# Beginning the last matmul stage of a fused attention and feed-forward layer inside the stage before it

**Profile.** How to read it: one execution, slowest core, us unless ns; L and a number is a source line. 1 busy time by engine, 2 the same in 40 slices (tenths; PEclk the granted TensorE clock), 3 DMA queues, 4 the chain that set the end, 5 groups by cost and what they waited for, 6 DMA issues and landing times.

```text
span 4109.6 us, 56715 instructions; the slowest of 8 cores (4084.3 to 4109.6 us)
## 1 busy us (share of the span) xinstructions
PE 3627.0 (88%) x17088; PEld 1631.9 (40%) x17088; DVE 1982.2 (48%) x3806; ACT 1218.5 (30%) x2178; POOL 178.6 (4%) x332
## 2 busy tenths in 40 slices
PE   1578888888886899999999999999995999999998
PEld 1233333333332344444444444444442444444444
DVE  4446556555655566666666666666660212011211
ACT  3345555555556222222222232222220000000000
POOL 0000000000000000000000000000000001000000
PEclk9799999999999999999999999999997999999999
DMA  5112122112211655555555555555548858995664
GB/s 155 39 24 39 29 37 45 32 30 39 39 31 33 121 116 124 124 128 134 134 134 116 124 116 122 126 131 134 134 108 279 279 207 278 270 291 209 241 220 149
DMA packets 209795, 526.07 MB, mean 128 GB/s; under 512 B 13408, under 2 KB 142432, under 8 KB 181344
## 3 DMA queue, kind: packets, MB, share of 16 engines
q0 software_dynamic: 45184, 167.79, 22.2%
q1 hardware_dynamic: 154816, 295.72, 21.9%
q10 hardware_dynamic: 9504, 58.92, 4.4%
HBM read 507.71 MB, written 148.90 MB: 160 GB/s over the span
## 4 chain that ended last, share of the span: by engine, by line
PE 70%; DVE 12%; issue 7%; DMA 7%; ACT 3%; DVEq 0%; ACTq 0%; SPq 0%; POOL 0%; POOLq 0%
PE ps_o L749 23%; PE ps_b L653 13%; PE ps_c L653 7%; PE ps_a L653 6%; PE bank_b L507 5%; PE bank_a L507 4%; DMA w_scr<-w2xy 4%; PE bank_c L507 3%; PE bank_o L626 3%; DVE us L1017 2%; PE bank_s L603 2%; DMA ust<-us_scr 2%; PE ps_h L676 1%; PE bank_t L584 1%; DVE hid L1014 1%
## 5 line engine op out<-in xcount | busy, mean ns | idle before, releaser
L749 PE MATMUL ps_o<-w2st,ust 128*128 128x512 f16 x4224 | 916.3, 380 | 41.4 <-DMA ust<-us_scr 41.4
L749 PEld LDWEIGHTS ps_o<-w2st,ust 128*128 128x128 bf16 x4224 | 414.0, 98 | 543.0 <-issue 47.2
L1154 ACT ACTIVATE attn<-bank_s,rk 128x512 bf16<-128x512 f32 (+3 forms) x640 | 396.8, 622 | 388.7 <-PE bank_s L603 246.1
L653 PE MATMUL ps_a<-x,wa 128*128 128x512 f16 x2048 | 486.6, 381 | 24.1 <-DMA wb<-w 24.1
L795 DVE SCALAR_TENSOR_TENSOR cacc<-ps_o,cacc 128x512 f32<-128x512 f32 x192 | 125.3, 687 | 690.4 <-PE ps_o L749 690.2
L927 DVE TENSOR_TENSOR zs<-zs,attn 128x512 bf16<-128x512 bf16 (+3 forms) x640 | 244.6, 382 | 143.2 <-ACT attn L1154 78.7
L653 PEld LDWEIGHTS ps_a<-x,wa 128*128 128x128 f16 x2048 | 198.3, 98 | 263.3 <-issue 31.2
L1290 ACT ACTIVATE w2xy<-ps_h 128x512 f16<-128x512 f32 x256 | 151.5, 599 | 314.5 <-PE ps_h L676 193.2
L653 PE MATMUL ps_b<-s2x,tw 128*128 128x512 f16 x1024 | 242.3, 379 | 0.0
L653 PE MATMUL ps_b<-x,wb 128*128 128x512 f16 x1024 | 242.0, 379 | 0.0
L653 PE MATMUL ps_c<-s1x,tw 128*128 128x512 f16 x1024 | 241.9, 379 | 0.0
(11 more groups left out here) (115 smaller groups left out, 4084.7 us busy)
## 6 DMA issues: line engine op xcount, KB each, us to landing
ust<-us_scr SPq DMA_DIRECT2D x112, 1024.0 KB, 12.2
us_scr<-us SPq DMA_DIRECT2D x64, 896.0 KB, 6.8
w2st<-w_scr ACTq DMA_DIRECT2D x56, 1024.0 KB, 11.2
w_scr<-w2t SPq DMA_DIRECT2D x64, 640.0 KB, 4.5
wa<-w POOLq DMA_DIRECT2D x64, 512.0 KB, 11.8
wb<-w POOLq DMA_DIRECT2D x64, 512.0 KB, 15.7
w2in<-w2p POOLq DMA_DIRECT2D x64, 512.0 KB, 6.5
ust<-so_scr SPq DMA_DIRECT2D x28, 1024.0 KB, 8.2
```

What stands on the lines that cost most here:

```text
L653: mm = e.matmul(bank[:], lhs[:, dc * 128:(dc + 1) * 128], xop(x, dc, c), start=(start and dc == 0), stop=(stop and dc == 7), skip_group_ch ...
L749: m = e.matmul(ps_o[tt][:], ust[wr][:, o:o + 128], rhs[:, j * 512:(j + 1) * 512], start=(kb == 0 and j == 0), stop=(kb == KB - 1 and j == 7))
L1154: e.activation(attn[g % 5][:, off:512], bank_s[g % 2][:, off:512], AF.Square, scale=rk[h % 2][:, j:j + 1]).then_inc(ac_g.h, ac_g.up(("sq", ...
```

**Timings so far.**

| what | value |
|---|---|
| time, median of 3 runs | 4107.45 us (lowest 4102.59) |
| the profiled execution's own time | 4111.16 us |
| span of its slowest core (of 4084.3 to 4109.6) | 4109.6 us |
| TensorE busy | 3627.0 us (88%) |
| VectorE busy | 1982.2 us (48%) |
| ScalarE busy | 1218.5 us (30%) |
| DMA, mean over the span | 128 GB/s |
| matmuls of the last stage (L749), x4224 | 916.3 us busy, 41.4 us of idle before them |

**Computes.**

```python
xn = _layernorm(x, axis=-1)                      # x: (8, 2048, 2048) float32
x = x + attn(xn) + ffn(xn)

def attn(h):                                     # 16 heads of 128
    q, k, v = h @ Wq.T, h @ Wk.T, h @ Wv.T       # Wq, Wk, Wv, Wo: (2048, 2048)
    q, k = feature_map(q), feature_map(k)        # layer norm of x * gamma + beta, per head
    a = tril(einsum('bqhd,bkhd->bhqk', q * 128 ** -0.5, k) ** 2)
    o = einsum('bhqk,bkhd->bqhd', a, v) / (a.sum(-1)[..., None] + 1e-5)
    return o @ Wo.T

def ffn(h):                                      # W1, W3: (8192, 2048), W2: (2048, 8192)
    hidden = silu(h @ W1.T) * (h @ W3.T)
    hidden = fwht(hidden)                        # Walsh-Hadamard over the 8192, / sqrt(8192)
    return hidden @ W2.T
```

**Change tried.** The buffers of the last stage are allocated in another order, as are the weight buffers of gate and up, so that the first blocks and accumulators of the last stage lie over parts that are read for the last time early. SyncE loads `ust` 0 in step 62 (counted from 0), and in step 63, after the W2 sums are stored, `ust` 1 and 2 and `w2st` 0 and 1, each after a wait for the matmul group that reads what lies beneath for the last time; these are issued ahead of the store of hidden sums of step 62. GpSimd loads `cacc` 0 and 3 before it waits in `ffn_ended`. TensorE no longer waits in `ffn_ended`: tiles 0 and 1 of block 0 are put before the last two Hadamard products, tile 2 between them, and each PSUM bank has its own wait (`bank_free`). All other loads of the last stage still come after `ffn_ended`. The work of each engine is the same in sum.

```diff
@@ -224,8 +224,12 @@
 
     fc = ExitStack()
     fsb, fps = alloc(fc)
-    wfa = [[fsb(f"wa_{m}{i}", [128, 2048], F16) for i in range(2)] for m in range(2)]
-    wfb = [[fsb(f"wb_{m}{i}", [128, 2048], F16) for i in range(2)] for m in range(2)]
+    wfa, wfb = [[None, None], [None, None]], [[None, None], [None, None]]
+    for i in range(2):
+        for m in range(2):
+            wfa[m][i] = fsb(f"wa_{m}{i}", [128, 2048], F16)
+        for m in range(2):
+            wfb[m][i] = fsb(f"wb_{m}{i}", [128, 2048], F16)
     tw1 = [fsb(f"tw1_{m}", [128, 1024], F16) for m in range(2)]
     tw2 = [fsb(f"tw2_{m}", [128, 1024], F16) for m in range(2)]
     tw4 = [fsb(f"tw4_{m}", [128, 1024], F16) for m in range(2)]
@@ -248,9 +252,30 @@
 
     bc = ExitStack()
     bsb, bps = alloc(bc)
-    cacc = [bsb(f"cacc_{i}", [128, 8 * 512], F32) for i in range(4)]
-    ust = [bsb(f"ust_{i}", [128, 2 * 8 * 512], BF16) for i in range(NR)]
-    w2st = [bsb(f"w2st_{i}", [128, 8 * 512], F16) for i in range(NR)]
+
+    ust, w2st, cacc = [None] * NR, [None] * NR, [None] * 4
+
+    def ust_alloc(i):
+        ust[i] = bsb(f"ust_{i}", [128, 2 * 8 * 512], BF16)
+
+    def w2st_alloc(i):
+        w2st[i] = bsb(f"w2st_{i}", [128, 8 * 512], F16)
+
+    def cacc_alloc(i):
+        cacc[i] = bsb(f"cacc_{i}", [128, 8 * 512], F32)
+
+    ust_alloc(1)
+    w2st_alloc(0)
+    w2st_alloc(1)
+    cacc_alloc(0)
+    ust_alloc(3)
+    cacc_alloc(3)
+    ust_alloc(2)
+    cacc_alloc(2)
+    ust_alloc(0)
+    w2st_alloc(2)
+    w2st_alloc(3)
+    cacc_alloc(1)
     wor = [[bsb(f"wor_{kh}{n}", [128, 8 * 512], F16) for n in range(2)] for kh in range(2)]
     ps_o = [bps(f"ps_o_{i}") for i in range(8)]
     bc.close()
@@ -349,11 +374,13 @@
                 e.dma_start(out=w2in[:], in_=w2p_d[u, q]).then_inc(
                     q_w2in.h, q_w2in.up(2 * u + q))
 
+        e.wait_ge(pe_f.h, pe_f.at(("P7", 1, NU - 1, 1)))
+        load_acc(e, 0, 0)
+        e.wait_ge(pe_f.h, pe_f.at(("P5", 1, NU - 1, 1)))
+        load_acc(e, 0, 3)
         ffn_ended(e)
         load_wo(e, 0, 0, 0)
         load_wo(e, 0, 1, 1)
-        load_acc(e, 0, 0)
-        load_acc(e, 0, 3)
         load_acc(e, 0, 2)
         load_wo(e, 0, 0, 1)
         load_acc(e, 0, 1)
@@ -415,11 +442,25 @@
                 e.dma_start(out=w2_out[u, c][:, 5:7, :],
                             in_=w2xy[:, 1024:2048].rearrange("p (i d) -> p i d", i=2)).then_inc(
                     q_w2o.h, q_w2o.up(k))
+                if k == 2 * NU - 1:
+                    e.wait_ge(pe_f.h, pe_f.at(("P1", 1, NU - 1, 1)))
+                    load_us_block(e, 1)
+                    e.wait_ge(pe_f.h, pe_f.at(("P6", 1, NU - 1, 1)))
+                    load_us_block(e, 2)
+                    e.wait_ge(pe_f.h, pe_f.at(("P2", 1, NU - 1, 1)))
+                    load_w2_block(e, 0)
+                    load_w2_block(e, 1)
                 if k > 0:
                     store_us(e, k - 1)
+                if k == 2 * NU - 2:
+                    e.wait_ge(pe_f.h, pe_f.at(("P3", 1, NU - 2, 1)))
+                    for i in range(2):
+                        e.wait_ge(q_us[i].h, q_us[i].at((NU - 3, i)))
+                    e.wait_ge(q_w2o.h, q_w2o.at(2 * NU - 4))
+                    load_us_block(e, 0)
         store_us(e, 2 * NU - 1)
         ffn_ended(e)
-        for w in range(14 * KB):
+        for w in range(3, 14 * KB):
             load_us_block(e, w)
 
     def store_us(e, k):
@@ -460,7 +501,6 @@
         tensor_attn(e)
         groups_ended(e)
         tensor_ffn(e)
-        ffn_ended(e)
         tensor_down(e)
 
     def st_read(e, key):
@@ -721,39 +761,64 @@
                     e.wait_ge(dv_f.h, dv_f.at(("c22", m, k)))
                     group(ps_c[m], B[m][:, 1024:2048], "s4", c, False, True, ("P3", m, u, c))
                 had(k, 1)
+        for tt in range(2):
+            down_tile(e, 0, tt)
         had(2 * NU - 1, 2)
+        down_tile(e, 0, 2)
         had(2 * NU - 1, 3)
         pe_f.seen["last"] = pe_f.n
 
-    def tensor_down(e):
-        for w in range(14 * KB):
-            wr, kb = w % NR, w % KB
-            q, n = divmod(w // KB, 7)
+    def bank_free(e, w, tt):
+
+        if w:
+            qb, n = divmod(w // KB - 1, 7)
+            e.wait_ge(dv_b.h, dv_b.at((qb, n, tt, len(PRODUCTS[n][1]) - 1)))
+            return
+        k = 2 * NU - 1
+        if tt == 0:
+            e.wait_ge(ac_f.h, ac_f.at(("silu", 0, k)))
+        elif tt == 1:
+            e.wait_ge(dv_f.h, dv_f.at(("hid", 0, k)))
+        elif tt < 6:
+            e.wait_ge(dv_f.h, dv_f.at(("c21" if tt < 4 else "c12", tt % 2, k)))
+        else:
+            e.wait_ge(dv_f.h, dv_f.at(("us6" if tt == 6 else "us7", k)))
+
+    def down_tile(e, w, tt):
+
+        wr, kb = w % NR, w % KB
+        q, n = divmod(w // KB, 7)
+        c, tl = divmod(tt, 4)
+        rhs = w2st[wr]
+        if kb == KB - 1 and len(WO_SUMS[n]) == 1:
+            kh, nn = WO_SUMS[n][0]
+            rhs = wor[kh][nn]
+        if tt == 0:
             e.wait_ge(q_bu[wr].h, q_bu[wr].at(w))
-            rhs = w2st[wr]
             if kb < KB - 1:
                 e.wait_ge(q_bw[wr].h, q_bw[wr].at(w))
             elif len(WO_SUMS[n]) == 1:
-                kh, nn = WO_SUMS[n][0]
-                rhs = wor[kh][nn]
                 e.wait_ge(q_wor[kh][nn].h, q_wor[kh][nn].at(q))
             else:
                 e.wait_ge(dv_b.h, dv_b.at(("wo", q, n)))
+        if kb == 0:
+            bank_free(e, w, tt)
+        for j in range(8):
+            o = c * 4096 + j * 512 + tl * 128
+            m = e.matmul(ps_o[tt][:], ust[wr][:, o:o + 128], rhs[:, j * 512:(j + 1) * 512],
+                         start=(kb == 0 and j == 0), stop=(kb == KB - 1 and j == 7))
+        if kb == KB - 1:
+            m.then_inc(pe_b.h, pe_b.up(("tile", q, n, tt)))
+            if tt == 7:
+                pe_b.seen[("blk", w)] = pe_b.n
+        elif tt == 7:
+            m.then_inc(pe_b.h, pe_b.up(("blk", w)))
+
+    def tensor_down(e):
+        for w in range(14 * KB):
             for tt in range(8):
-                c, tl = divmod(tt, 4)
-                if kb == 0 and w:
-                    qb, nb_ = divmod(w // KB - 1, 7)
-                    e.wait_ge(dv_b.h, dv_b.at((qb, nb_, tt, len(PRODUCTS[nb_][1]) - 1)))
-                for j in range(8):
-                    o = c * 4096 + j * 512 + tl * 128
-                    m = e.matmul(ps_o[tt][:], ust[wr][:, o:o + 128], rhs[:, j * 512:(j + 1) * 512],
-                                 start=(kb == 0 and j == 0), stop=(kb == KB - 1 and j == 7))
-                if kb == KB - 1:
-                    m.then_inc(pe_b.h, pe_b.up(("tile", q, n, tt)))
-            if kb == KB - 1:
-                pe_b.seen[("blk", w)] = pe_b.n
-            else:
-                m.then_inc(pe_b.h, pe_b.up(("blk", w)))
+                if w or tt > 2:
+                    down_tile(e, w, tt)
 
 
     def vector_program(e):
@@ -1104,7 +1169,7 @@
         groups_ended(e)
         scalar_ffn(e)
         ffn_ended(e)
-        for w in range(14 * KB):
+        for w in range(2, 14 * KB):
             if w % KB < KB - 1:
                 load_w2_block(e, w)
```

**Estimate beforehand.** The prediction took the kernel to be bound by loads at the passage: TensorE starts 23 us earlier, less 3 us of new load waits, so 20 us off 4107 gives 4087 us, with a range of 4072 to 4105.

**After the run.** Run time stayed within half a per cent, down by 0.39%.

The median fell from 4106.77 to 4089.90 us, with a ratio of 0.9961 (95% interval 0.9947 to 0.9976): 16 us off, somewhere between 10 and 22. The medians are of six executions each; the ratio leaves out one of each kernel that was far slower than the rest (4747.91 and 4362.69 us). The forecast was 4087 us.

The account below looks back on a forecast made before the run.

Parts of the forecast that it names:

- The bound of the passage: Between gate and up and the last stage: loads bind, not matmuls; all 39 us of idle set the end.
- Landing 25 us after issue: Start of the last stage: 9.9 MB at 250 to 346 GB/s take 28 to 40 us; `w2st` 0 lands at 3103.
- Issue of `w2st` 0: In step 63 on SyncE: issued after the W2 store, near 3078 us, behind 4 MB of `ust` 1 and 2.
- What is given back: In the last stage: later loads are asked for only near 3125 us, costing 3 us of new waits.
- The feared outcome: Last stage: `w2st` 0 lands no earlier than 3120, late `ffn_ended` starves blocks 2 to 4 by 20 us more; 4120 us.
- TensorE's part: Before the last two Hadamard products: tiles 0 and 1 go first, so `ffn_ended` comes near 3125 in place of 3094.

**Why the prediction was right, and where its terms were off.**

The kernel was forecast at 4087 us and measured 4089.9, from 4106.8. **The main cause is that the first loads of the last stage are issued while gate and up still runs, so that block 0 is complete sooner.** Block 0 is `ust` 0 (2 MB) and `w2st` 0 (1 MB). With every one of those loads put back behind the wait for all of gate and up, the last two Hadamard products back ahead of block 0, and TensorE's separate waits for the PSUM banks and the layout kept, the ratio to the kernel before was 1.0006 and the idle stretch was 39.7 us again, as before (39.3); with the early loads it is 24.4 us.

Why block 0 took 31 us before shows in the DMA queues of that kernel from 3094 to 3126 us (q0 GpSimd's, q10 ScalarE's, q1 SyncE's: packets, MB, share of the 16 engines' time):

```profile
q0 software_dynamic: 305, 2.17, 38.2%
q10 hardware_dynamic: 441, 3.22, 32.2%
q1 hardware_dynamic: 316, 2.33, 23.8%
```

All three were given their loads within 0.5 us, and while all three were busy they took turns (212, 217 and 215 packets from 3102 to 3122 us). The last that TensorE waited for was `ust` 0, and 7.72 MB moved until SyncE's queue had brought these 2 MB. After the change `ust` 0 has landed before, and what is waited for is `w2st` 0.

- **The bound of the passage: right.** The passage is the stretch from the end of gate and up to the last matmul of the kernel. The prediction took all of TensorE's idle time at its start to be waiting for loads, and on the path that sets the end. From the end of gate and up to the first matmul of the last stage the slowest core took 43.2 us before (3125.89 less 3082.66) and 24.7 after (3102.05 less 3077.32). These 18.5 us reach the end nearly whole: up to the last matmul the same cores are 18.3 us apart (1015.8 and 997.5).
- **Landing 25 us after issue: right in size, for partly other reasons.** It was 25.25 us. The estimate spread 9.9 MB evenly over the time. In fact 86% of the bytes from 3070 to 3082 us (3.28 of 3.81 MB) were accumulators, while the W2 store at the head of SyncE's queue took 14.8 us to land; with the accumulator loads put back behind the wait it took 3.8 us and `w2st` 0 landed after 14.6. The Trainium skill, in "DMA: Bandwidth & Descriptors", section "Queues, rings and completion order", says that each DMA engine takes turns between queues packet by packet. The trace agrees, by the packets that the profile counts: from 3076 to 3084 us, where both queues were busy, it has 568 of GpSimd's against 595 of SyncE's, but 2.20 MB against 0.61. That points to the size of the packets as what divided the bytes; no run varied it. Another part is that the store's first packets came only after 3075 us, some 4.5 us after its issue.
- **Issue of `w2st` 0: mis-sized.** The prediction put it 2 us after the W2 store's issue; it was 6.0 us (3070.52 to 3076.56), since SyncE spent 4.3 us on issuing the four halves of `ust` 1 and 2 and 1.1 us on the store ahead of them. That is the 4 us by which the start came later than forecast: 18.5 us gained in place of 23.
- **What is given back: right in kind, less in size.** Three us of new load waits were allowed; the trace has 2.7 us (1.7 for the fifth block, 1.0 for a hidden block). The prediction let the kernel before run without a hole once it had started; it had one of 2.1 us, at 3627 us, which the new one doesn't have, so the net cost on the slowest core is 0.6. The wait for all of gate and up ended 40 us after its last matmul group, where 42 was forecast. The feared outcome, blocks 2 to 4 starved by 20 us, stayed away.
- **TensorE's part: not priced, and it matters.** The prediction named the tiles ahead of the last two Hadamard products only as a cost. With the early loads kept, and TensorE alone doing these products first and then waiting for all of gate and up, the ratio was 0.9977 in place of 0.9961, and the passage was 7.7 us longer (1005.2 against 997.5), because the early loads push the landing of the last store from 5.3 to 29.2 us after its issue. So of the 18.3 us, 10.6 come from the early loads alone and 7.7 from letting TensorE start without those products and the store that the loads delay.
- **The accumulators: a trade.** Their early loads make the start later, yet with these loads alone put back behind the wait the kernel stood at a ratio of 0.9967 to the kernel before, no better than the whole change: the hole fell to 12.6 us and TensorE waited 13.1 us for full banks some 70 us later.
- **The order in SyncE's queue: not weighed.** With `w2st` 0 issued ahead of `ust` 1 and 2 the hole fell to 12.9 us, later load waits rose from 2.7 to 7.1 us, and the mean passage was 4.3 us shorter than after the change (992.1 against 996.4).

The span of the profiled core fell by 23.7 us. About 5.3 of that is gate and up ending sooner on that core (3082.66 and 3077.32), which also differs by that much between cores of one run, and isn't put down to the change.

What stays open: whether the gains on the two parts of the remaining hole, the slow W2 store and the place of `w2st` 0 in the queue, would add if both were removed. That wasn't tried.

**What to carry to other kernels.**

When a stage boundary is bound by loads, issue the first loads over buffers that die early, and look at what shares their queue: here a small-packet store at its head, slowed by large loads from another queue, and loads ahead of the one that is needed first both pushed the landing. Moving a load earlier also moves a store later; an engine that waits for "everything ended" then pays for it, so give it the waits that it needs and no others. Moving bytes out of a full stretch of the DMA engines mostly moved the wait here: judge by the sum of the waits, not by the first hole.

**What the runs showed of the hardware.**

- A store of 640 KB in 1 KB packets landed after 3.8 us when its queue ran alone and after 14.8 us beside 4 MB of loads from another queue in 3.9 KB packets. While both were busy (3076 to 3084 us) the queues shared by packets, 568 to 595, and not by bytes, 2.20 to 0.61 MB. Before the change three busy queues with packets of about 8 KB did the same: from 3102 to 3122 us they had 212, 217 and 215 packets, and 1.61, 1.65 and 1.63 MB.
- Before the change the hole was of two sizes. In each pair of cores (0 and 1, 2 and 3, 4 and 5, 6 and 7) the one whose gate and up ended later had it at 39.3 to 39.8 us, the other at 32.9 to 33.7; with all loads put back it was 39.0 to 39.7 and 33.1 to 35.0. After the change it was 24.3 to 26.3 us on all eight, so the slowest core gained more than the mean (18.3 us against 13.6 in the passage). The Trainium skill, in "HBM Reference", section "Specifications (TRN2)", says that the two cores of a pair share the bandwidth of their HBM. The pairs in these runs fit that: before the change core 5 moved 332 GB/s at the start of its hole (3085 to 3094 us) and 270 in the rest of it, and core 4, the later one, 229 and 251 in its own. Each core's times count from its own first instruction, and no run here has one core of a pair idle, so the cause of the two sizes is argued and not shown.
- TensorE's granted clock was 0.50 through the hole in both kernels, that is 1.2 of 2.4 GHz, and back at 1.00 in the window from 3112 us after the change, behind 0.73 in the first 10 us; before the change it was 0.86 in the first 14 us and 1.00 from 3140 us. The shorter hole doesn't spare the stretch at the lower clock: the first 16 matmuls of the last stage took 6.27 us, where 128 took 27.79 us later in the stage, 3.5 us for 16.
